# A graph attention pass with its row weighting moved four tiles ahead, a third product bank and block numbers loaded eight at a time

**Profile.** The page is one execution under the profiler, slowest core; times in us unless marked ns, Lnnn a source line. Parts: engine busy times, 40 slices in busy tenths (PEclk is TensorE's granted clock), DMA queues, the critical chain, the costliest instruction groups (busy, mean ns, idle before and its releaser), DMA issues. The chain is left out here.

```text
span 3297.5 us, 52223 instructions
## 1 busy us (share of the span) xinstructions
PE 2567.3 (78%) x10882; PEld 1568.5 (48%) x10929; DVE 2006.9 (61%) x4498; ACT 708.1 (21%) x2064; POOL 1678.5 (51%) x1770
## 2 busy tenths in 40 slices
PE   3779999996799999999856666666650687878785
PEld 2469999993344444444633334444430333333344
DVE  6767777774455555555647777777769223232257
ACT  2410000002500000000244545454421100000025
POOL 0047777770066666666046555555510577777700
PEclk8889999998999999999967776666665656566688
DMA  3157777775166666666233333332310333333401
GB/s 113 48 149 215 212 215 215 213 211 138 52 209 198 198 194 197 197 199 184 55 99 90 82 85 83 84 85 79 85 25 8 122 105 104 104 105 105 99 15 39
DMA packets 232521, 413.48 MB, mean 125 GB/s; under 512 B 110955, under 2 KB 132637, under 8 KB 232187
## 3 DMA queue, kind: packets, MB, share of 16 engines
q0 software_dynamic: 112640, 347.94, 37.2%
q1 hardware_dynamic: 118741, 62.72, 6.9%
q10 hardware_dynamic: 930, 0.18, 0.0%
HBM read 381.37 MB, written 29.32 MB: 125 GB/s over the span
## 5 line engine op out<-in xcount | busy, mean ns | idle before, releaser
L735 POOL DMA_INDIRECT edges<-tab,edges x880 | 833.2, 947 | 699.6 <-SPq L1745 166.7
L735 POOL DMA_INDIRECT acc<-tab,edges x440 | 416.2, 946 | 331.0 <-DVE edges L813 196.0
L1768 PE MATMUL ps<-edges,oh 128*128 128x256 f32 x880 | 455.5, 632 | 103.3 <-DMA edges<-tab,edges 35.8
L827 DVE SCALAR_TENSOR_TENSOR big<-ps,edges 128x512 f32<-128x512 f32 x440 | 328.8, 749 | 130.8 <-PE ps L852 123.2
L1754 DVE TENSOR_SCALAR oh<-iota_n,edges 128x128 f32<-128x128 f32 x440 | 166.3, 379 | 394.8 <-PE ps L1768 381.8
L850 PEld LDWEIGHTS ps<-acc,big 128*128 128x128 f32 x2640 | 365.2, 192 | 22.9
L1768 PEld LDWEIGHTS ps<-edges,oh 128*128 128x128 f32 x880 | 201.6, 280 | 357.3 <-issue 355.8
L850 PE MATMUL ps<-acc,big 128*128 128x128 f32 x2640 | 366.7, 275 | 0.0
L848 PE MATMUL ps<-acc,big 128*128 128x256 f32 x880 | 300.3, 423 | 25.6 <-DVE big L827 12.6
L1113 PE MATMUL ps<-big,acc 128*128 x837 | 253.8, 381 | 4.7 <-DVE acc L1080 2.4
L1095 DVE TENSOR_TENSOR turned<-ps,edges 128x512 f32<-128x512 f32 x220 | 152.2, 692 | 158.1 <-PE ps L1113 158.1
(11 more groups left out here) (316 smaller groups left out, 3761.0 us busy)
## 6 DMA issues: line engine op xcount, KB each, us to landing
edges<-tab,edges POOLq DMA_INDIRECT x1034, 3.2
acc<-dl_d SPq DMA_DIRECT2D x55, 256.0 KB, 4.4
tab<-edges SPq DMA_DIRECT2D x48, 256.0 KB, 2.0
acc<-tab,edges POOLq DMA_INDIRECT x583, 3.7
edges<-rec_d SPq DMA_DIRECT2D x440, 4.0 KB
tab<-big SPq DMA_DIRECT2D x24, 132.0 KB
x_d<-xs SPq DMA_DIRECT2D x1, 3072.0 KB
tab<-big SPq DMA_DIRECT2D x3, 1024.0 KB
```

The source lines that it names most:

```text
L735: pool.indirect_dma_start(rows_at[:, u, 0:width], None, table, bass.IndirectOffsetOnAxis(reci[:, n, SRC:SRC + 1], 0)).then_inc(s_g[u], 16)
L827: dve.scalar_tensor_tensor(ohc[:, n % KD, :, :], iota_four, rec[:, n, DST:DST + 1], rec[:, n, COEF:COEF + 4].rearrange("p (c o) -> p c o", ...
L1768: nc.tensor.matmul(one(ps[:, at, 0:D]), oh[:, u, :], ring[:, u, 0:D], start=False, stop=True, skip_group_check=True).then_inc(s_q, 1)
```

**Timings so far.**

| what | us |
|---|---|
| median of 3 runs | 3300.7 |
| profiled execution | 3299.24 |
| its span | 3297.5 |
| TensorE busy | 2567.3 (78%) |
| VectorE busy | 2006.9 (61%) |
| GpSimd busy | 1678.5 (51%) |
| ScalarE busy | 708.1 (21%) |

**Task.**

```python
h = (x @ W).reshape(n, HEADS, C)                    # 8 heads of 32
a_src = jnp.sum(h * att_src[None], axis=-1)
a_dst = jnp.sum(h * att_dst[None], axis=-1)
e = a_src[src] + a_dst[dst]
e = jnp.where(e > 0, e, NEG_SLOPE * e)
emax = jax.lax.stop_gradient(jax.ops.segment_max(e, dst, num_segments=n))
ex = jnp.exp(e - emax[dst])
denom = jax.ops.segment_sum(ex, dst, num_segments=n)
alpha = ex / denom[dst]
msg = h[src] * alpha[:, :, None]
out = jax.ops.segment_sum(msg, dst, num_segments=n).reshape(n, OUT) + bias
```

**Modification.** Weighting moves from two to four tiles ahead of the addition. The products go through three banks (0, 1 and 3) instead of two; the turned one-hot matrices have one bank (2) instead of two, so each round waits until ScalarE has copied the one before. VectorE's registers with block numbers are loaded by eights, aligned to multiples of eight tiles and at the first use, instead of eleven at each group's start: 55 loads instead of 40. The exponents come one step earlier (u = 6).

```diff
-        QB, TB, ROUNDS = 2, (2, 3), 3
+        SUMS, ROUNDS, AHEAD = (0, 1, 3), 3, 4
+        QB = len(SUMS)
...
-                            act.activation(oht[:, 4 * P * r:4 * P * r + n], ps[:, TB[r % 2], 0:n], ACT.Copy).then_inc(s_t4k, 1)
+                            act.activation(oht[:, 4 * P * r:4 * P * r + n], ps[:, 2, 0:n], ACT.Copy).then_inc(s_t4k, 1)
...
-                def windows_of_group(k):
-                    return nc.values_load_multi_w_load_instructions(
-                        win[0:1, U + k * V:U + (k + 1) * V], engines=DVE_ONLY, min_val=0, max_val=NW - 1,
-                        skip_runtime_bounds_check_because="the plan clamps the window")[1]
+                ws = {}
+
+                def window_of(n):
+                    if n not in ws:
+                        m = n // U * U
+                        ws.update(enumerate(nc.values_load_multi_w_load_instructions(
+                            win[0:1, U + m:2 * U + m], engines=DVE_ONLY, min_val=0, max_val=NW - 1,
+                            skip_runtime_bounds_check_because="the plan clamps the window")[1], m))
+                    return bass.ds(ws[n], 1)
...
-                    a = one(acc2[:, bass.ds(ws[0], 1), 0:GQ])
+                    a = one(acc2[:, window_of(k * V), 0:GQ])
...
-                    a = one(acc2[:, bass.ds(ws[u], 1), 0:GQ])
-                    dve.tensor_tensor(a, a, ps[:, n % QB, 0:GQ], ALU.add).then_inc(s_acc, 1)
+                    a = one(acc2[:, window_of(n), 0:GQ])
+                    dve.tensor_tensor(a, a, ps[:, SUMS[n % QB], 0:GQ], ALU.add).then_inc(s_acc, 1)
...
-                    if j >= 0:
-                        ws = windows_of_group(j)
                     for u in range(V):
...
-                        if u == 7 and 0 <= k < NG:
+                        if u == 6 and 0 <= k < NG:
                             exponents(k)
...
-                        if j >= 0 and u + 2 < V:
-                            message(j * V + u + 2)
-                        if 0 <= k < NG and u + 2 >= V:
+                        if j >= 0 and u + AHEAD < V:
+                            message(j * V + u + AHEAD)
+                        if 0 <= k < NG and u + AHEAD >= V:
                             dve.wait_ge(s_p, k + 1)
-                            message(k * V + u + 2 - V)
+                            message(k * V + u + AHEAD - V)
...
-                        last = nc.tensor.matmul(ps[:, TB[h % 2], P * (u % 4):P * (u % 4 + 1)], upper(oh2[k % B3][:, u, :]), upper(ident[:, :]),
+                        last = nc.tensor.matmul(ps[:, 2, P * (u % 4):P * (u % 4 + 1)], upper(oh2[k % B3][:, u, :]), upper(ident[:, :]),
...
-                            nc.tensor.matmul(ps[:, n % QB, 0:GQ], oh2[j % B3][:, u, :], ring2[j % B3][:, u, :],
+                            nc.tensor.matmul(ps[:, SUMS[n % QB], 0:GQ], oh2[j % B3][:, u, :], ring2[j % B3][:, u, :],
...
-                            wait_at_least(pe, s_t4k, ROUNDS * k + max(0, u - 1))
+                            wait_at_least(pe, s_t4k, ROUNDS * k + u)
```

**Forecast.** VectorE was taken to set the pace of the pass. 3300.7 - 57 (product waits) + 12 (running maximum), loads unchanged, gave 3255.7, set to 3254 us for a small chance of cheap loads; range 3225 to 3283 us.

**Effect.** Change in run time: -2.9%.

The changed kernel takes 3205.38 us, median of four runs (3200.8 to 3205.66), against 3302.44 us before, the median with a fourth run added: a ratio of 0.9706, 95% interval 0.9689 to 0.9724.

The account below looks back on a forecast made before the run.

Parts of the forecast that it names:

- That VectorE sets the pace, and that its idle time is late products and register loads: Attention pass: VectorE busy 523.1 of 680.0 us; of 156.9 idle, 69.8 end with a product, 63.3 stand before rescalings.
- The price of a load: VectorE's register loads: by the register, 1.29 us per eight, no change; or like TensorE's 591 ns, some 37 us gained.
- Waits for products: VectorE's additions: four tiles ahead and three banks remove three quarters of 76.8 us of waits, about 57 us.
- The single turning bank costs TensorE and not VectorE: Turning of one-hot matrices: one bank gives TensorE some idle time, VectorE none; no size given.
- The running maximum reached too early: First steps of groups: VectorE sometimes arrives before ScalarE's turned scores; 0.3 us in each of 40 groups, 12 us back.
- That VectorE's own work stays: VectorE in the pass: the additions and weightings themselves stay; no gain or loss counted.
- The strongest way to the slower side: Each load stalls 1.78 us, 28 us more; product waits stay 70 us, running maximum adds 12: about 3334 us; slower: 0.06.

**Why the forecast had the direction and missed the size.**

The main cause of the measured 97 us: VectorE, which sets the pace of the attention pass, lost 88 us of idle time there (170.5 to 82.3). The deeper schedule took most of its waits for late products, and the short register loads halved its pauses at loads. With the loads of eleven kept and only weighting four ahead, the third product bank, the single turning bank and the earlier exponents, the kernel took 3219.5 us, 82 us less than the kernel before beside it (3301.0); with the loads of eight alone, 3246.3 us, 55 us less. Together they give 97 and not 137 us, so what each is worth depends on the other: 82 or 41 us for the deeper schedule, 55 or 14 for the loads. Where the schedule was deep, the long pause had let TensorE catch up: its product for step 3 of a group (the fourth) had started by the end of VectorE's long chain of maxima in 31 of 38 groups with the long loads and in 9 with the short ones. The short loads made the waits for products longer there, 26.9 us instead of 10.9 (tiles at multiples of eight left out in both), and in the shallow schedule shorter, 55.6 instead of 74.3.

**That VectorE sets the pace, and that its idle time is late products and register loads: right.** The pass became 98 us shorter, which is VectorE's 88 us of idle time and 9.9 us of its busy time. Idle time at loads fell from 69.3 to 35.2 us and before the other additions from 83.7 to 26.9 us.

**The price of a load: the step that failed.** The forecast saw two prices, by the register (1.29 us of idle time for eight, no change in sum) and that of TensorE's own loads of eight (591 ns, 37 us gained), and took the first. VectorE's loads of eight took 597 ns, as TensorE's did, and left 35.2 us of idle time instead of 71. The Trainium skill, DMA: Bandwidth & Descriptors, section "Latency and other measured facts", gives `tensor_load` a floor of about 600 ns; the aligned loads of eight here agree. The Trainium skill, Runtime: NRT & Kernel Launch, section "Instruction fetch mechanics", tells of about 200 ns per register for the loads (ldr) that the runtime inserts; eight in 597 ns here do not go by that, while eight that begin elsewhere took 1846 ns, 231 each. The evidence against the chosen price was in the trace before: loads of eleven in 1.3 us in every fourth group and 2.5 us in the rest, so that the count could not be all that is paid for. The pause of 1.78 us that the forecast scaled down was a mean of two: about 2.06 us behind each of 30 slow loads and 0.85 us behind each of 9 fast ones.

What decides is where the load begins. With eights that begin five registers past a multiple of eight, a load took 1846 ns and the kernel 3244.4 us, 39 more. That is nearly 2504 x 8 / 11 = 1821 ns: among the loads measured here, the price by the register fits those that do not begin on a multiple of four.

**Waits for products: right in size, by another road.** The forecast took 57 us off, because three banks and four weighted tiles would let TensorE make a third product during VectorE's long chain of maxima, which stands between the additions of steps 0 and 1. The waits fell by 56.8 us, or by 47.4 (74.3 to 26.9) if tiles at multiples of eight are left out on both sides; that the first figure meets the forecast is partly luck. TensorE mostly does not make the third product, the one for step 3, in that chain. Its timeline after, which shows one such chain (VectorE is in it from 2208.4 to 2212.0 us):

```profile
2205.04 0.68 PE L1595 MATMUL ps<-edges,acc 128*128 128x264 f32 x2
2205.56 0.39 PE L1582 MATMUL ps<-ident,acc 128*128 128x128 bf16 x4
2206.31 0.68 PE L1595 MATMUL ps<-edges,acc 128*128 128x264 f32 x2 [0.36 <-DVE acc L1461]
2210.80 0.61 PE L1582 MATMUL ps<-ident,acc 128*128 128x128 bf16 x4 [3.81 <-ACT ohk L1398]
2211.21 1.19 PE L1595 MATMUL ps<-edges,acc 128*128 128x264 f32 x2
2212.19 0.53 PE L1582 MATMUL ps<-ident,acc 128*128 128x128 bf16 x3
2212.51 1.19 PE L1595 MATMUL ps<-edges,acc 128*128 128x264 f32 x2
```

and ScalarE's in the same stretch, with VectorE's addition of step 3:

```profile
2206.96 3.31 ACT L1390 ACTIVATE big<-iota_n,edges 128x128 f32<-128x128 f32 x11
2210.18 0.57 ACT L1398 ACTIVATE ohk<-ps 128x512 bf16<-128x512 f32 x1
...
2213.85 0.43 DVE L1461 TENSOR_TENSOR acc<-acc,ps 128x264 f32 x1 [0.52 <-PE ps L1595]
```

TensorE has made the products for steps 0 and 1 and stands for 3.81 us before the second round of turning one-hot matrices, whose only bank ScalarE empties after the eleven squares in its first row here. The product for step 2 starts at 2211.21, just in time; the one for step 3 starts at 2212.51, after the chain, and VectorE waits 0.52 us for it. By the chain's end the product for step 3 has started in 9 of 38 groups after the change and in none before; with the loads of eleven kept beside the deeper schedule, in 31 (in the kernel before, two banks rule it out). What was won lies after the chain (steps 3 and 4 of a group: 45.7 to 20.3 us, again without multiples of eight) and behind the exponents (steps 9 and 10: 21.4 to 0.7 us), where weighted rows now lie ready. Both depths were needed: 3266.8 us with weighting two ahead, 3237.0 with two banks.

**The single turning bank costs TensorE and not VectorE: right in the shallow schedule, open in the deep one.** TensorE's waits for the copies grew from 52 to 127 us when one bank was tried with the loads of eight alone, and that kernel took 3250.6 against 3246.3 us, within their intervals. In the changed kernel the wait for the copy is what holds up TensorE in the chain shown above, so the bank may have a part in the 20.3 us that VectorE still waits at steps 3 and 4. The deeper schedule with two turning banks was not tried.

**The running maximum reached too early: did not happen.** The forecast allowed 12 us; VectorE's waits for the turned scores are 22.7 us against 21.7 before, and nearly all of both lies in the first two groups, before the first addition. Later groups wait 1.2 us in sum after the change.

**That VectorE's own work stays: right, although its busy time fell by 9.9 us.** The durations of its instructions in the pass add up to 644.9 us before and 646.2 after. But an addition that follows at once mostly starts 0.08 us before the recorded end of the instruction ahead, and busy time counts such an overlap once. The overlaps grew from some 80 to 91 us, as 101 additions and 5 rescalings follow an idle stretch after the change where 137 and 39 did before.

**The strongest way to the slower side** wanted 1.78 us of idle time per load whatever its size, with TensorE as late as ever. Loads of eight left 0.64 us each (35.2 / 55).

Taking the measured load (35.2 for 69.4 us) and no loss at the running maximum, the forecast's own sum would be 3300.7 - 57 - 34 = 3210 us, 5 above the measured time. Part of that closeness is luck, as the 57 us came by another road. The 12 us allowed for the running maximum were the second, smaller miss. The range, whose low end was 3225 us, had left the short load outside.

**What to carry to other kernels.**

Load block numbers and other register values in runs that begin on an aligned boundary, eight at a time, and read the spread of a load's duration before pricing it: two levels in it at the same count say that something besides the count is paid for. Depth given to one stage of a pipeline alone gave less here: three banks with weighting two ahead took 3266.8 us, two banks with weighting four ahead 3237.0, both together 3205.4. Savings can depend on each other, so price the second one in the schedule that the first one leaves.

**What the runs showed of the hardware that had not been expected.**

A register load on VectorE's queue takes 597 ns for eight registers that begin at a multiple of eight, 1846 ns for eight that begin five past it, 1.30 us for eleven that begin at a multiple of four and 2.50 us for eleven that do not. ScalarE's loads of eleven show the same two levels, 1.21 and 2.38 us, and are unchanged. The eights that begin elsewhere were tried at that one place only. Recorded VectorE instructions overlap by some 0.08 us when nothing lies between them, so that busy time falls as idle stretches go, with the same instructions. TensorE's granted clock in the pass, as a share of 2.4 GHz, moved with the schedule, from 0.66 (change with weighting two ahead) to 0.78 (change). A product instruction's median was 647 ns before and 461 ns after. Of those that ran wholly in a stretch at one of the clock's two levels, 271 were at the upper (median 386 ns) and 509 at the lower (median 647 ns) before, and 481 and 314 after, with the same medians. So the products became shorter as more of them ran at the upper level. That the schedule caused this is likely but was not tested by itself, and how much of the 97 us comes by that way was not separated.
